# First chunk of x loaded in six early pieces, and idle products on TensorE in the opening and in the last tiles

### Which function is being tuned?

```python
x = layernorm(x + attn(x))          # 32 query heads, 8 kv groups, head size 128, rope, causal
x = layernorm(x + xattn(x, ctx))    # keys and values from ctx; softmax over 64 feature rows, 8 heads
x = layernorm(x + ffn(x))           # routing = softmax(xf @ gate_w.T), 8 experts
# ffn: (xf * (routing @ in_scale)) @ sign(weight).T * (routing @ out_scale) + bias
```

### What does the change do?

Chunk 0 of x is loaded in six pieces rather than twelve: three for the first tile, three for the other three tiles together, with one semaphore for each set. SyncE issues its piece of the three tiles ahead of the large weight load, and ScalarE issues all of its four pieces before its first copy. TensorE gets transposes (13) and matmuls (18) whose results nobody reads: eight transposes after the first tile's turn, five ahead of the first projection, and matmuls ahead of some waits of tiles 12 to 15.

```diff
+BEFORE_SCALE_OUT = {14: 3, 15: 3}
+BEFORE_SIGN_PRODUCT = {12: 2, 13: 3, 14: 2, 15: 4}
+BEFORE_SCALE_IN = {15: 1}
...
-        def load_piece(eng, t, k):
+        def load_piece(eng, tiles, k, done):
 
             rows, at = LAYOUT[k]
-            eng.dma_start(resid[rows, t, :], xt[at, t, :]).then_inc(x_tile_loaded[t], 16)
+            eng.dma_start(resid[rows, tiles, :], xt[at, tiles, :]).then_inc(done, 16)
...
-            for t in range(PAIRS):
-                load_piece(sp, t, 0)
-                if t == 0:
-                    sp.dma_start(stage[:, :, 0:D], wqkv[0, :, :, 0:D]).then_inc(wk_loaded, 16)
+            load_piece(sp, slice(0, 1), 0, x_tile_loaded)
+            sp.dma_start(stage[:, :, 0:D], wqkv[0, :, :, 0:D]).then_inc(wk_loaded, 16)
+            load_piece(sp, slice(1, PAIRS), 0, x_rest_loaded)
             sp.dma_start(stage[:, :, D:GCOLS], wqkv[0, :, :, D:GCOLS]).then_inc(wqkv_loaded, 16)
...
+            def idle_turns(count):
+
+                for _ in range(count):
+                    nc.tensor.transpose(ps[:, BANK_PROJ, 0:P], ident, ident)
+
+            def idle_products(count):
+
+                for _ in range(count):
+                    mm(ps[:, BANK_XS, :], sign_w[:, 0, 0:P], sign_w[:, 0, :], start=True, stop=True)
...
-                    if c == 0:
-                        pe.wait_ge(x_tile_loaded[t], 16 * len(LAYOUT))
+                    if t == 0:
+                        pe.wait_ge(x_tile_loaded, 16 * len(LAYOUT))
+                    if t == 1:
+                        pe.wait_ge(x_rest_loaded, 16 * len(LAYOUT))
...
                     last.then_inc(x_turned, 1)
+                    if t == 0:
+                        idle_turns(8)
...
                     if first and j == 0:
+                        idle_turns(5)
                         pe.wait_ge(x_low_done, PAIRS)
...
                 if live(s - 5):
+                    idle_products(BEFORE_SCALE_OUT.get(s - 5, 0))
                     scale_out(s - 5)
...
                 if live(s - 5):
+                    idle_products(BEFORE_SIGN_PRODUCT.get(s - 5, 0))
                     sign_product(s - 5)
...
                 if live(s - 4):
+                    idle_products(BEFORE_SCALE_IN.get(s - 4, 0))
                     scale_in(s - 4)
...
-                    if t < 2:
-                        load_piece(act, t + 2, 1)
-                        load_piece(act, t + 2, 2)
...
-                    for t in range(2):
-                        load_piece(act, t, 1)
-                        load_piece(act, t, 2)
+                    for k in (1, 2):
+                        load_piece(act, slice(0, 1), k, x_tile_loaded)
+                    for k in (1, 2):
+                        load_piece(act, slice(1, PAIRS), k, x_rest_loaded)
```

More of the change, by code:

```diff
@@ L170, in decoder_layer @@
         x_loaded = {c: sem(f"x_loaded{c}") for c in range(1, CHUNKS)}
-        x_tile_loaded = [sem(f"x_tile_loaded{t}") for t in range(PAIRS)]
+        x_tile_loaded, x_rest_loaded = sem("x_tile_loaded"), sem("x_rest_loaded")
         const_loaded, bo_loaded = sem("const_loaded"), sem("bo_loaded")
```

### What does the profiler show before the change?

One profiled execution on the slowest core, in us unless ns is written; L12 is line 12 of the kernel. 1 busy time (PEld: TensorE's weight loads), 2 busy tenths in 40 slices (PEclk: granted clock), 3 DMA queues, 4 the chain that ended last, 5 costly groups with the idle time before them and its releaser, 6 DMA issues.

```text
span 1216.3 us, 28939 instructions
## 1 busy us (share of the span) xinstructions
PE 1177.4 (97%) x12000; PEld 986.8 (81%) x12000; DVE 826.5 (68%) x1397; ACT 574.1 (47%) x1010; POOL 643.9 (53%) x610
## 2 busy tenths in 40 slices
PE   6999999999999999999999999999999999899995
PEld 4778888888888888888888888888888888687874
DVE  5666766675657565766667666756575666999983
ACT  3534444444444444444444444444444445546763
POOL 4645754464545554364436444645455544248885
PEclk9999999999999999999999999999999999999997
DMA  9100101000100110011001010001001000301221
GB/s 239 55 2 1 36 6 53 1 3 34 54 1 2 36 53 1 1 36 54 1 1 36 1 53 1 17 20 53 1 1 36 1 1 1 93 26 50 73 55 44
DMA packets 13794, 37.45 MB, mean 31 GB/s; under 512 B 3632, under 2 KB 4272, under 8 KB 11744
## 3 DMA queue, kind: packets, MB, share of 16 engines
q1 hardware_dynamic: 13280, 35.09, 9.3%
q10 hardware_dynamic: 384, 0.52, 0.2%
HBM read 31.41 MB, written 4.19 MB: 29 GB/s over the span
## 4 chain that ended last, share of the span: by engine, by line
PE 85%; DVE 8%; issue 4%; POOL 1%; DMA 1%; ACT 1%; DVEq 0%; SPq 0%; POOLq 0%; ACTq 0%
PE ps L374 14%; PE ps L376 14%; PE ps L375 14%; PE ps L407 10%; PE ps L409 9%; PE ps L408 9%; PE ps L430 4%; PE ps L397 2%; PE ps L398 2%; PE ps L384 2%; PE ps L478 1%; DMA resid<-in_x 1%; DVE x_sum L1139 1%; DVE xsum L1149 1%; PE ps L364 1%
## 5 line engine op out<-in xcount | busy, mean ns | idle before, releaser
L1411 POOL TENSOR_TENSOR swapped<-swapped,tables 128x512 f32<-128x512 f32 x160 | 206.9, 1293 | 350.7 <-ACT swapped L717 346.9
L717 ACT ACTIVATE swapped<-ps 64x512 f32<-64x512 f32 x320 | 189.9, 594 | 382.8 <-PE ps L376 380.2
L374 PE MATMUL ps<-x_high,w_high 128*128 128x512 f32 x768 | 303.1, 395 | 2.8 <-DVE by_cos L996 1.4
L376 PE MATMUL ps<-x_high,w_low 128*128 128x512 f32 x768 | 300.0, 391 | 0.0
L375 PE MATMUL ps<-x_low,w_high 128*128 128x512 f32 x768 | 300.0, 391 | 0.0
L996 DVE TENSOR_TENSOR by_cos<-ps,tables 128x512 f32<-128x512 f32 x160 | 110.8, 692 | 251.3 <-ACT swapped L717 181.9
L407 PE MATMUL ps<-wo_high,o_high 128*128 128x512 f32 x512 | 203.2, 397 | 0.6 <-DVE o_low L938 0.6
L409 PE MATMUL ps<-wo_high,o_low 128*128 128x512 f32 x512 | 199.5, 390 | 0.0
L408 PE MATMUL ps<-wo_low,o_high 128*128 128x512 f32 x512 | 199.3, 389 | 0.0
L1419 POOL TENSOR_TENSOR q_rot<-by_cos,swapped 128x512 f32<-128x512 f32 x128 | 166.8, 1303 | 14.3 <-DVE by_cos L996 5.1
L374 PEld LDWEIGHTS ps<-x_high,w_high 128*128 128x128 f32 x768 | 144.8, 189 | 32.9 <-DVE by_cos L996 2.0
(11 more groups left out here) (118 smaller groups left out, 1727.6 us busy)
## 6 DMA issues: line engine op xcount, KB each, us to landing
stage<-in_wqkv SPq DMA_DIRECT2D x7, 1536.0 KB, 6.1
stage<-in_wo SPq DMA_DIRECT2D x8, 1024.0 KB, 4.8
ctx_t<-in_ctx SPq DMA_DIRECT2D x16, 256.0 KB, 2.8
out<-final SPq DMA_DIRECT2D x16, 128.0 KB, 2.3
out<-final SPq DMA_DIRECT2D x32, 64.0 KB, 2.0
resid<-in_x SPq DMA_DIRECT2D x3, 512.0 KB, 12.7
resid<-in_x SPq DMA_DIRECT2D x6, 256.0 KB, 13.5
stage<-in_wqkv SPq DMA_DIRECT2D x1, 1280.0 KB, 8.8
```

The source lines that it names most:

```text
L374: mm(acc, w_high[:, k, cols], x_high[:, k, tok], start=(k == 0), stop=False)
L376: last = mm(acc, w_low[:, k, cols], x_high[:, k, tok], start=False, stop=(k == KT - 1))
L717: return nc.scalar.activation(dst, src, ACT.Copy)
L1411: gp.tensor_tensor(pairs, pairs, sin.unsqueeze(1).to_broadcast([P, 4, 2 * T]), ALU.mult)\
```

### How fast was the old version?

| what | value |
|---|---|
| time, median of three runs | 1214.92 us (1212.22 to 1216.4) |
| the profiled execution's own time, and its span | 1218.13 us, 1216.3 us |
| TensorE busy over the span | 97% |
| granted TensorE clock, mean over the span | 0.992 |
| granted clock, 1180 to 1190, 1190 to 1200, 1200 to 1208 us | 0.83, 0.83, 0.69 |
| sign product, first matmul to the next work behind it: tile 12, 13, 14, 15 | 3.47, 1.93, 3.34, 3.82 us |

### Did it help?

The kernel needs nearly the same time, 0.39% less.

The change made the kernel faster: 1212.89 us against 1217.61 us, medians of 20 runs each (1210.84 to 1215.10, and 1210.88 to 1221.79). The ratio is 0.9961, 95% interval 0.9952 to 0.9971, or 4.7 us less. The profiled execution of after took 1214.51 us.

What follows compares the result with a forecast made beforehand. TensorE, busy 97% of the span, was taken to bound the kernel, with gains only at its two edges: 1214.9 - 4.3 (opening) - 3 (tail) = 1207.6 us, range 1204 to 1211.6.

Steps and rivals of the forecast that it cites:

- Up to 4.5 us go; I count 3 us: Tail, tiles 12 to 15: idle products holding the clock save up to 4.5 us, of which 3 us is counted.
- The discount for products that delay real work or fail to hold the clock: Tail: some idle products cost time or leave the clock low, and another wait takes over; 4.5 us becomes 3 us.
- I count 4.3 us: Opening: earlier loads give 3 us and full clock 2.4 us, 5.4 us together, of which 4.3 us is kept.
- the transfers would cap the gain: Opening: transfers already run at full share, so the second chunk is hardly complete before 16 to 17 us; 4.3 us kept.
- the 2.4 us counted for the clock: Opening, first projection: idle transposes keep TensorE going so its twelve products run near full clock, 2.4 us less.
- Nothing later returns it, since TensorE sets the pace from there: After the opening: the 4.3 us gained there lasts to the end, because TensorE sets the pace.

### Why was the prediction wrong?

It said 1207.6 us (1204 to 1211.6), 7.3 us less: 4.3 from the opening and 3 from the tail. The kernel took 1212.89 us against 1217.61, 4.7 us less. It was faster, as forecast, but the gain came from one end only. Of the 5.3 us between forecast and time, 2.6 are gain that did not come. The other 2.7 are the start of the sum: 1214.9 us is the median of three runs of the kernel before, and twenty give 1217.61. The opening was counted too high and the tail too low, so the total came nearer than its parts, which is luck.

**The main cause of the measured gain is the tail.** The eighteen idle products ahead of the waits of tiles 12 to 15, alone, made the kernel faster by 3.6 us between the medians and by 5.0 us by the ratio (0.9959, 0.9941 to 0.9976); the early loads and idle transposes alone left it where it was (ratio 0.9998, 0.9978 to 1.0018). From the start of tile 12's sign product (the product with the signs of the weights) to the end, the five traces with these products show 29.3 us each; the three without show 33.6, 33.8 and 36.2 us, with the clock granted between 0.50 and 0.83 in parts of it. With the products the runs also spread less: 10.9 us in 20 runs before and 4.3 us in 20 after, 6.5 us in 12 with the products alone and 8.4 us in 12 without them.

**"Up to 4.5 us go; I count 3 us" in the tail: mis-sized, too low.** The discount for products that delay real work or fail to hold the clock was not needed in the traces. They held it through the last sign product in all five, and in the two profiles compared the full 4.5 us went (33.8 to 29.3 us). Nor was the profile of before the worst case: another execution with the old tail spent 2.5 us more there than it did. The times alone do not rule out 3 us, since the interval of the kernel with these products alone is 2.9 to 7.2 us.

**"I count 4.3 us" in the opening: mis-sized, too high.** The rest of the first chunk landed at 10.1 us and not at 8.5 to 9, the first projection started at 14.3 us and not at 13, and the second chunk came at 18.5 us and not at 16 to 17. That the transfers would cap the gain was right; the cap was lower, 2.7 to 2.9 us in the two profiles compared. Even that pair flatters it. The turn of the last chunk of x came at 27.9, 28.8 and 29.6 us in the three traces with early loads, and at 29.4, 29.6, 30.7 and 31.8 us in four with the old loads, 1.6 us between the means (an eighth trace, whose extra matmuls held the turn back, is left out). Nor is the clock there assured. With the same opening as the change, another execution ran the first three of the first projection's twelve products at the lower level (0.43 us and more from one to the next, against 0.23). With the old opening, the kernel with the tail's products alone reached the upper level within these twelve, from 19.4 us on, where the profile of before ran all twelve at the lower one; so the 2.4 us counted for the clock were the price of one execution.

**"Nothing later returns it, since TensorE sets the pace from there": failed.** TensorE sets the pace, and for that very reason a stall in its instruction stream counts in full: between iterations 1 and 31 (an iteration is one group of heads on one chunk) the eight traces take 970.4 to 973.0 us with their stalls and 969.9 to 970.4 without. Each iteration's 128 score matmuls are 256 instructions, a weight load and a matmul each, in 1.5 us. Where a boundary of a 256-instruction block fell near their end, TensorE waited 0.3 to 1.5 us for no operand in 17 of 50 cases. The change's 13 transposes moved that boundary by 26 instructions, from matmul 103 to 109 to matmul 116 to 120 of every fifth iteration, and the stalls became more frequent: 12 of 18 such stretches in the three traces with the boundary there, 5 of 32 in the five with it at the old place. The stretch between iterations 1 and 31 took 972.1 to 973.0 us in those three and 970.4 to 971.7 us in the five: 1.3 us more on average, of the 1.6 us that the opening gave. Adding 28 instructions to the kernel with the tail's products alone, to put the boundary in the worse place, gave 1214.19 us; adding 52, which brings it back, gave 1212.03 us. More idle transposes in the same wait (19 in place of 8), which bring the change's own boundary back, gave 1211.28 us, ratio 0.9947 (0.9929 to 0.9965) against the change's 0.9961 (0.9952 to 0.9971).

That the opening's gain is near zero net is shown to about 2 us, the width of its interval to either side. That the stalls take about 1.3 us of it rests on eight traces, one execution each; the timed intervals alone do not separate the two places, and part of the 2.2 us between 28 and 52 more is in the opening, which was 2.4 us later in the one profile than in the other. What stays open is whether the shares of stalled stretches hold over many executions.

### What carries over to other kernels?

Idle work that fills TensorE's waits paid here in the last tiles, where waits of 0.5 to 1.45 us stood between ever fewer stages of real work and the clock fell to its lower level; read the granted clock of such stretches, and judge the gain by several executions, since the clock lost there varies. Time won at the start of a long TensorE-bound kernel has to be followed through the trace to the end, matmul by matmul: waits put down to "issue" inside dense runs of small matmuls move when the number of instructions ahead of them changes. So compare kernels whose instruction counts differ with that in mind, before a small difference is put down to the edit itself.

### What did the runs show of the hardware?

One DMA queue carries nothing but packets of 16,384 bytes of the kind "instruction". There are 95 or 96 of them in a run and as many blocks of 256 TensorE records, so they are taken for TensorE's instructions. The DMA view of after, from 513 to 519 us, the queue's packets, MB and share:

```profile
q8 instruction: 1, 0.02, 1.0%
```

Pairing packets and blocks in their order, over some 750 boundaries in eight traces, no block's first instruction started less than 1.2 us after the end of the packet that began near the start of the block before it, and the stalled blocks started close to that bound, 1.2 to 1.6 us after that end. The packets take 0.9 to 1.65 us. Why the new place is worse shows in the length of the block before: without a stall it lasts 2.4 to 2.6 us with the boundary at matmul 116 to 120, and 3.5 to 4.3 us with it at 103 to 109, since more of it is score matmuls. At the new place all 12 packets that began after that block was entered (0.5 to 1.3 us after) came with a stall, and the six that began ahead of it did not; at the old place nine that began up to 0.9 us after did no harm, and the five that began 1.6 to 3.6 us after stalled. What makes a packet begin early or late was not found. The Trainium skill, "Runtime: NRT & Kernel Launch", section "Instruction fetch mechanics", says that each engine's instruction memory is refilled in blocks of 16 KiB, or 256 instructions, and that the cost of a boundary is mostly hidden. The traces agree with the size; most boundaries are hidden here, and those that stall late in a score stretch cost up to 1.45 us each.

In the second part VectorE paces the kernel, and one of its small instructions takes 0.23 us at some tiles and 1.36 to 1.39 us at others, with a few between. VectorE and GpSimd in the timeline of the kernel before, at two tiles:

```profile
1168.18 0.23 DVE L1170 TENSOR_SCALAR routing<-r_exp,r_inv 128x16 fp32r<-128x16 f32 x1
1168.24 1.33 POOL L1511 TENSOR_TENSOR x_biased<-x,fbias_row 128x512 f32<-128x512 f32 x1
...
1175.64 1.36 DVE L1170 TENSOR_SCALAR routing<-r_exp,r_inv 128x16 fp32r<-128x16 f32 x1
1175.68 1.29 POOL L1511 TENSOR_TENSOR x_biased<-x,fbias_row 128x512 f32<-128x512 f32 x1
```

At the second tile it ends at 1177.00 us, 0.03 us after GpSimd's addition. A tile with the short form is 0.67 us shorter (7.44 against 8.11 us from one cross-attention sum to the next). Between four and eight of the 16 tiles had the long one, differently from trace to trace, so part of the spread between executions comes from here. The Trainium skill, "SBUF — State Buffer", section "SBUF: two separate sides", says that GpSimd shares one pair of ports with VectorE's two-port modes and its instructions with two SBUF inputs, as an exclusive lock that whichever starts first holds for the whole instruction. The end times agree with GpSimd holding it; the profile puts VectorE's start 0.04 us ahead of GpSimd's, and no run here tested it.
